# An adaLN block on one core: the lower mask and weight rows loaded, masked and turned earlier, the second modulation's columns half a step later

**Profiler page.** How to read it: one execution, slowest core, us unless ns; L and a number is a source line. 1 busy time by engine, 2 the same in 40 slices (tenths; PEclk the granted TensorE clock), 3 DMA queues, 4 the chain that set the end, 5 groups by cost and what they waited for, 6 DMA issues and landing times.

```text
span 1164.1 us, 13047 instructions
## 1 busy us (share of the span) xinstructions
PE 1126.4 (97%) x4789; PEld 529.6 (45%) x4789; DVE 650.3 (56%) x829; ACT 395.7 (34%) x715; POOL 340.9 (29%) x348
## 2 busy tenths in 40 slices
PE   5989999999999989999999999999999999999998
PEld 3544544545444434444444444444444444444444
DVE  4879957766675776867666666564432222222222
ACT  0322036656463444544544545443330000000000
POOL 1133327457644433434443334331110000000000
PEclk9989899999999999999999999999999999999999
DMA  9993221335344356655555556421744433434320
GB/s 346 401 341 86 73 70 40 108 91 172 135 163 127 94 132 186 175 136 137 148 148 138 147 140 150 109 64 37 271 154 153 148 136 128 151 113 151 103 103 37
DMA packets 88736, 167.10 MB, mean 144 GB/s; under 512 B 18592, under 2 KB 53152, under 8 KB 85984
## 3 DMA queue, kind: packets, MB, share of 16 engines
q1 hardware_dynamic: 77168, 125.88, 34.5%
q0 software_dynamic: 11504, 40.38, 11.7%
HBM read 117.47 MB, written 48.76 MB: 143 GB/s over the span
## 4 chain that ended last, share of the span: by engine, by line
PE 78%; DVE 9%; DMA 4%; SPq 3%; issue 2%; ACT 2%; POOL 1%; DVEq 1%; POOLq 0%; ACTq 0%
PE pA L1108 26%; PE pA L977 13%; PE pA L1204 12%; PE pB L1108 12%; PE pB L1204 12%; DVE work L1321 3%; DMA work<-in_L_wmod 2%; PE pB L966 2%; DMA work<-in_L_ffn_up_w 1%; DVE work L1484 1%; SPq L461 1%; ACT work L757 1%; SPq L482 1%; SPq L451 1%; DVE work L1319 1%
## 5 line engine op out<-in xcount | busy, mean ns | idle before, releaser
L1108 PE MATMUL pA<-work 128*128 128x512 f16 x1680 | 380.0, 381 | 7.8 <-ACT work L877 4.5
L1108 PEld LDWEIGHTS pA<-work 128*128 128x128 f16 x1680 | 164.7, 98 | 209.1 <-ACT work L877 6.4
L977 PE MATMUL pA<-work 128*128 128x512 f32 x512 | 229.5, 604 | 2.8 <-ACT work L779 1.1
L1108 PE MATMUL pB<-work 128*128 128x512 f16 x752 | 176.8, 380 | 1.5 <-DVE work L1484 1.5
L977 PEld LDWEIGHTS pA<-work 128*128 128x128 f32 x512 | 97.3, 194 | 118.1 <-issue 114.7
L1204 PE MATMUL pA<-work 128*128 128x512 f16 x672 | 147.6, 379 | 0.0
L700 POOL DMA_DIRECT2D h_scratch<-work x84 | 64.4, 766 | 276.7 <-DVE work L1498 276.5
L877 ACT ACTIVATE work<-pA 128x512 f32<-128x512 f32 x126 | 75.0, 595 | 188.2 <-PE pA L1108 188.0
L1204 PE MATMUL pB<-work 128*128 128x512 f16 x630 | 138.4, 379 | 0.0
L1498 DVE SCALAR_TENSOR_TENSOR work<-work 128x512 f16<-128x512 f16 x84 | 69.5, 828 | 104.1 <-ACT work L883 104.1
L757 ACT ACTIVATE work<-pB,small 128x128 f32<-128x128 f32 x256 | 92.3, 477 | 84.2 <-PE pB L966 77.7
(11 more groups left out here) (134 smaller groups left out, 937.2 us busy)
## 6 DMA issues: line engine op xcount, KB each, us to landing
work<-h_scratch SPq DMA_DIRECT2D x16, 1376.0 KB, 6.0
h_scratch<-work POOLq DMA_DIRECT2D x84, 256.0 KB, 3.3
work<-in_L_wmod SPq DMA_DIRECT2D x10, 2048.0 KB, 17.7
work<-in_L_ffn_gate_w SPq DMA_DIRECT2D x84, 128.0 KB, 3.7
work<-in_L_ffn_up_w SPq DMA_DIRECT2D x84, 128.0 KB, 3.7
work<-in_L_ffn_down_w SPq DMA_DIRECT2D x96, 112.0 KB, 2.6
work<-in_L_attn_data SPq DMA_DIRECT2D x16, 512.0 KB, 4.4
x_scratch<-work POOLq DMA_DIRECT2D x16, 512.0 KB, 5.6
```

Source lines behind the costliest of these rows:

```text
L977: last = pe.matmul(pA[:, 2 * par(t) + h, :], hT1[par(t)][:, c, :], wT[:, c, h * H:(h + 1) * H], start=(c == 0), stop=(c == KT - 1))
L1108: last = pe.matmul(ps, w[:, m, c], bc[b][:, mv_, s, c], start=begin, stop=(i == n - 1 and c == KT // 2 - 1 and s == 1), skip_group_check=True)
```

**Timings so far.**

- median of 3 runs: 1166.69 us (1166.21 to 1168.19)
- the profiled execution: time, span: 1165.9 us, 1164.1 us
- busy PE (TensorE) / DVE (VectorE) / ACT (ScalarE) / POOL (GpSimd): 97% / 56% / 34% / 29%
- granted TensorE clock, 46.5 to 62 us / 62 to 68.5 us / 135 to 156 us: 0.94 / 0.61 / 0.76
- DMA moved, 10 to 46.5 / 46.5 to 62 / 62 to 68.5 / 74 to 111 us: 393 / 406 / 386 / 186 GB/s
- first matmul of `attend(5, 1)` starts at: 155.66 us, after 1.05 us of waiting for VectorE's copy of the bounds (L1391)

**Reference program.**

```
mod = (silu(c) @ wmod).reshape(1, 6, 1, 1024)         # wmod 1024 x 6144
sa, ca, ga, sb, cb, gb = mod[:, 0..5]
ga, gb = sign * max(|.|, 0.25)                        # both gates clamped
h = layernorm(x) * (1 + ca) + sa                      # x 2048 x 1024
bm = mask.reshape(32, 32, 32, 32).sum(axis=(1, 3)) > 0
w = weight * bm per 32x32 block                       # 1024 x 1024
x = x + ga * (h @ w.T + bias)
h = layernorm(x) * (1 + cb) + sb
g, u = (h @ (gate_w*gate_s).T), (h @ (up_w*up_s).T)   # int32 weights, 2752 wide
x = x + gb * ((silu(g) * u) @ (down_w*down_s).T)
```

**Change tried.** The sync engine queues the lower mask and weight rows right behind the upper ones, then piece 4, the next two tiles, and pieces 5, 6 and 7. VectorE reduces the lower mask and masks the lower weight before it sums piece 4, normalises tile 2 and only then sums piece 5. TensorE totals the lower mask after three of the eight products of `attend(0, 0)`, turns the four lower rows between the products of `attend(1, 0)`, and forms the gate's row after `attend(0, 1)`. The second modulation's columns move from behind `attend(4, 1)` to behind `attend(5, 0)`, the turn of the bounds from `attend(5, 0)` into `attend(5, 1)`, the wait for the bounds' copy to before `attend(6, 0)`; their PSUM places move from bank 3 to bank 0 of pA.

```diff
-        colp2 = pA[:, 3, 0:2 * KT]
-        boundT, boundp = pA[:, 3, P:2 * P], pA[:, 3, 3 * P:3 * P + 4]
+        colp2 = pA[:, 0, 0:2 * KT]
+        boundT, boundp = pA[:, 0, P:2 * P], pA[:, 0, 3 * P:3 * P + 4]
...
                     sp.dma_start(wst[r], w_v[r]).then_inc(w_loaded[r], 16)
-                if g == 0:
-                    load_piece(4)
-                    load_piece(5)
+            load_piece(4)
             for i in range(2):
                 sp.wait_ge(x_copied, i + 1)
                 sp.wait_ge(z_done[0], i + 1)
                 load_x(i + 2)
+            load_piece(5)
             load_piece(6)
             load_piece(7)
...
-                if h == 0:
+                if h == 0 and ks[0] == 0:
...
-            attend(0, 0)
-            attend(1, 0, range(0, 4))
+            attend(0, 0, range(0, 3))
             mask_total_of(1)
-            attend(1, 0, range(4, KT))
+            attend(0, 0, range(3, KT))
+            turn_rows(4)
+            for n in range(5, KT):
+                attend(1, 0, range(2 * n - 10, 2 * n - 8))
+                turn_rows(n)
+            attend(1, 0, range(6, KT))
+            pe.wait_ge(wT_ready, 2 * KT - 4)
+            attend(0, 1)
             pe.wait_ge(mask_bits, 2)
             pe.wait_ge(cols1_ready, 2)
             gate_row(2, rowp[0])
-            for n in range(4, KT):
-                turn_rows(n)
-            pe.wait_ge(wT_ready, 2 * KT - 4)
-            attend(0, 1)
             transpose(0, 2)
             attend(1, 1)
 
             for t in range(2, NT + 1):
+                if t == 6:
+                    pe.wait_ge(bma_copied, 1)
+                if t <= LAST:
+                    attend(t, 0)
                 if t == 5:
-                    attend(t, 0, range(0, 3))
-                    pe.wait_ge(bounds_in, 4)
-                    pe.transpose(boundT[0:4, :], bmx, ident).then_inc(bounds_turned, 1)
-                    attend(t, 0, range(3, 6))
-                    pe.wait_ge(bounds_max, 2)
-                    pe.matmul(boundp, ...).then_inc(bounds_out, 1)
-                    attend(t, 0, range(6, KT))
-                elif t <= LAST:
-                    attend(t, 0)
+                    pe.wait_ge(pair_free, 3)
+                    for v in (3, 4):
+                        columns(v, colp2[:, KT * (v - 3):KT * (v - 2)])
...
                 if t == 5:
-                    pe.wait_ge(bma_copied, 1)
-                if t <= LAST:
+                    attend(t, 1, range(0, 4))
+                    pe.wait_ge(bounds_in, 4)
+                    pe.transpose(boundT[0:4, :], bmx, ident).then_inc(bounds_turned, 1)
+                    attend(t, 1, range(4, 6))
+                    pe.wait_ge(bounds_max, 2)
+                    pe.matmul(boundp, ...).then_inc(bounds_out, 1)
+                    attend(t, 1, range(6, KT))
+                elif t <= LAST:
                     attend(t, 1)
-                if t == 4:
-                    pe.wait_ge(pair_free, 2)
-                    for v in (3, 4):
-                        columns(v, colp2[:, KT * (v - 3):KT * (v - 2)])
...
-            for h in range(2):
-                sum_half(2, h)
             mask_rows_of(1)
+            sum_half(2, 0)
             norm1(2)
+            sum_half(2, 1)
```

More of the change, by code:

```diff
@@ L1071, in _ @@
             for t in range(2, NT + 1):
+                if t == 6:
+                    pe.wait_ge(bma_copied, 1)
+                if t <= LAST:
+                    attend(t, 0)
                 if t == 5:
-                    attend(t, 0, range(0, 3))
-                    pe.wait_ge(bounds_in, 4)
-                    pe.transpose(boundT[0:4, :], bmx, ident).then_inc(bounds_turned, 1)
-                    attend(t, 0, range(3, 6))
-                    pe.wait_ge(bounds_max, 2)
-                    pe.matmul(boundp, one[0:4].to_broadcast([4, P]), bdiag[0:4], start=True, stop=True)\
-                      .then_inc(bounds_out, 1)
-                    attend(t, 0, range(6, KT))
-                elif t <= LAST:
-                    attend(t, 0)
+                    pe.wait_ge(pair_free, 3)
+                    for v in (3, 4):
+                        columns(v, colp2[:, KT * (v - 3):KT * (v - 2)])
                 if t <= LAST - 1:
@@ L1090, in _ @@
                 if t == 5:
-                    pe.wait_ge(bma_copied, 1)
-                if t <= LAST:
+                    attend(t, 1, range(0, 4))
[3 more added lines that the diff above has]
+                    pe.wait_ge(bounds_max, 2)
+                    pe.matmul(boundp, one[0:4].to_broadcast([4, P]), bdiag[0:4], start=True, stop=True)\
+                      .then_inc(bounds_out, 1)
+                    attend(t, 1, range(6, KT))
+                elif t <= LAST:
                     attend(t, 1)
-                if t == 4:
-                    pe.wait_ge(pair_free, 2)
-                    for v in (3, 4):
-                        columns(v, colp2[:, KT * (v - 3):KT * (v - 2)])
                 if t in END:
```

**Forecast.** TensorE, busy 97% of the span, was taken to bound the kernel. Gains of 8.0 and 8.2 us, less 3.8 for a grown wait and 1.5 for clock, gave about 11 us: 1155.5 us, range 1151 to 1162.

**Effect.** Run time stayed within half a per cent, down by 0.18%.

Timed beside the kernel before, 22 runs of each, the changed kernel took 1165.39 us (1163.08 to 1167.28) against 1167.36 us: ratio 0.9982, 95% interval 0.9974 to 0.9989. It is faster by 2.0 us, not by 11. Its profiled execution took 1163.08 us, with a span of 1161.2 us: it was the fastest of the 22.

A forecast was written before the change was run, and what follows sets the result against it.

The forecast's parts named there:

- The early waits: TensorE before and after the lower mask's total: waits of 4.85 and 1.06 us and about 2.1 us of clock go, 8.0 us.
- The step that failed: VectorE before normalising tile 3: loses its 3.90 us wait, moves up only about 4.3 us while TensorE moves up 8.0.
- TensorE's wait at the transposes of tile 4: Transposes of 111.86 us: the wait of 0.74 us grows to about 4.5, giving back 3.8 us.
- VectorE's wait of 3.90 us for TensorE's transposes: Before VectorE normalises tile 3: from there it works without a gap to the columns, so it moves up about 4.3 us.
- the start of the mask's sums: VectorE's reduction of the masks, expected from about 44.5 us, so that TensorE's early waits go.
- The low clock after the wait: TensorE after the grown wait at the transposes of 111.86 us: the clock falls again, charged with 1 to 2 us.
- The columns: Columns half a step later: about 2.7 us wait, 1.7 slow columns, 2.8 clock and 1.05 bounds wait go, 8.2 us.
- The way to the other side: Gate's second piece lands some 10 us late, TensorE waits at the gate's row, clock falls: 1172 us; slower given 0.06.

**Why 2 us came of a forecast of 11.**

**The main cause.** Reordering mask, weight and pieces takes TensorE's early waits away, but between 80 and 145 us TensorE can go no faster than VectorE hands it normalised tiles, and VectorE came no earlier. That shows where VectorE's chain of work ends: the residual of tile 4, behind the last sum, starts 100.5 us after the second columns (those of the first modulation's scale, at 39.57 us before) with only the reordering in place, and 100.6 us before. With only the reordering the kernel took 1167.1 us, the same as before (ratio 1.0001); with only the second modulation's columns and the bounds moved it took 1160.7 us (0.9943), which is less than the 1165.4 us of both together. All of the gain is the later columns', and with them in place the reordering costs 4.7 us. What kept VectorE back was in part GpSimd: its two additions of the bias now held up VectorE's next two instructions by 4.27 us, and with the additions cut to 8 columns the changed kernel took 1158.0 us instead of 1165.4.

**The early waits.** The prediction took 8.0 us of waiting and slow clock out of TensorE's stretch from 57 to 74 us. Against the trace it was read from, that held nearly: counted from the second columns, the second product of tile 1 (`attend(1, 1)`) ends 6.5 us earlier in the changed kernel (ScalarE starts to clear it at 85.20 - 41.54, against 89.69 - 39.57 before), although the transposes of the upper weight rows took 6.65 instead of 3.87 us in this execution. But that trace had a bad stretch there. In the three other kernels with the old order the wait for the lower mask was 3.6 us, not 4.85, and the eight matmuls behind it took 4.8 to 5.0 us, not 5.76. So some 2 of the 8 us belonged to one execution and not to the kernel.

**The step that failed: that VectorE moves up by about 4.3 us.** In the profiled execution it moved back. The first row behind the two long ones, the addition for tile 0's residual, started at 88.76 us instead of 85.48, and TensorE's wait at the transposes of tile 4 (step 3 of the products) grew from 0.74 to 8.50 us, not to 4.5. Counted from the second columns, to be free of where an execution stands by then, that row starts 47.2 us behind them, against 45.9 before and 44.8 with only the later columns; with tile 4 normalised earlier, and the same order up to there, it starts at 44.8 too. So VectorE stayed where it was, and fell back where the upper rows were turned slowly.

I counted VectorE's wait of 3.90 us for TensorE's transposes as time to be had. It covered something. When the gate is ready, GpSimd starts two additions of the bias over 1024 columns; before, they ran for most of that wait. With the wait gone VectorE's next two instructions, which normalise tile 3 and multiply tile 0's product by the gate, fall beside them and take 2.93 and 3.37 us. With the additions cut to 8 columns the same two take 0.81 and 1.22 us: a hold-up of 4.27 us, the size of the move that I had forecast. Part of it was paid in the old order already, where the first of the two took 1.39 and 2.44 us in two executions. The cut took 7.4 us from the changed kernel and 0.1 us from the kernel with only the later columns. The rows do not add up to that difference: the wait at the transposes of tile 4 fell by 4.27 us, but more matmuls ran slowly behind it, so that TensorE's stretch up to 190 us became only 1.4 us shorter; 2.4 us came from the upper rows' transposes at full clock, and the rest lies behind 190 us, which the change does not touch, and in intervals of up to 3 us. Without the additions the reordering does bring the end of VectorE's chain forward, from 98.0 to 95.3 us after the second columns; with them it went from 99.4 to 101.9. The Trainium skill, on its page "SBUF — State Buffer" under "Who interferes with whom", says that a VectorE instruction with two SBUF inputs contends with a GpSimd instruction that reads SBUF, and calls what they contend for an exclusive lock. The multiplication by the gate has two such inputs, and the trace agrees: 3.37 us beside the additions, 1.22 without.

The reordering also gave VectorE a wait that it did not have. The gate's row now follows the second product of tile 0 on TensorE, and VectorE waited for it 1.17 to 1.19 us in all four reordered kernels. That goes far to explain why even without the additions VectorE moved up by less than 3 us and not by 4.3: its next row after the two starts 43.3 us after the second columns with only the later columns, and 40.6 us with the reordering.

The other part of VectorE's lag, 3.5 us at the start of the mask's sums (48.01 against 44.5 us), arose in code that the change does not touch: the transposes of the upper rows began at 43.71 us, not 41.38, and they ran slowly. They took 3.87 us in all four profiles with the old order, and 3.87, 3.87, 5.35 and 6.65 us in the four with the new one. One kernel's code gave both, so the order alone does not decide it; whether it makes the slow case likelier is open.

**The low clock after the wait.** I charged 1 to 2 us. After 8.50 us of standing still, the sixteen transposes took 3.36 us, against 1.97 us in the kernel with only the later columns, where the wait was 1.79 us: 1.4 us, as charged. Elsewhere it was more. With waits of 3.28, 4.23 and 8.49 us the transposes took 3.68, 3.67 and 3.68 us, and the 32 matmuls behind them 15.13, 14.85 and 14.55 us instead of 13.90: 2.9, 2.6 and 2.4 us. After none of the short waits at that place (0.16 to 1.79 us) did either grow.

**The columns.** The forecast was 8.2 us for the columns and bounds. Alone they gave 6.4 us: the right mechanism, some 2 us less in time. The rows show the full sum once: from the transposes of tile 4 to those at the end of step 7, near 190 us, the execution with only the later columns took 75.7 us, against 84.4 before. The 2.67 us wait, the 1.05 us wait for the bounds and most of the low clock behind them are gone; the columns themselves, 5.4 us in two parts before (1.84 and 3.54), take 3.63.

**What the order of one normalisation is worth.** With tile 4 normalised before the sum of piece 7, not behind it, the changed kernel took 1161.75 us, 3.6 us less. Its one wait became three that add up to 5.45 us, but the matmuls at a low clock behind them took back what that saved: in the two profiled executions the stretch from the transposes in step 2 to those at the end of step 7 is no shorter (101.0 against 100.4 us). So the gain stands in the times, and its place is not shown.

**The way to the other side** that I named, the gate's second piece landing late, did not come about: its sum began at 68.81 us with no wait for it, and on TensorE the gate's row followed the products without one.

**What stays open.** The 4.7 us that the reordering costs are only in part placed. In the profiled executions with and without it, both with the later columns, the second modulation's columns start 105.2 and 101.3 us after the second columns: 3.9 us, of which 2.5 are VectorE's chain standing later and 1.4 the slow transposes behind the long wait. The 2.5 us were not there (0.1 us) in the execution with tile 4 normalised earlier, whose upper rows were turned at full clock. How often the changed kernel turns them slowly is not known. A kernel with the additions moved to another time, rather than cut, was not tried.

**What to carry to other kernels.**

Before counting an engine's wait as time that a change can win, look at what the other engines do during it: work that hid in the wait may hold up the next instructions once it is gone. Read the size of a wait or of a slow stretch from more than one execution. When the bounding engine is brought forward, follow the engine that feeds it to the point where it next has slack; only the feeder's shift there reaches the end. Try the parts of a change alone: here one half was worth three times the whole.

**What the runs showed of the hardware.**

- VectorE beside GpSimd's addition of two SBUF tiles: normalising 128x1024 float32 took 2.93 us instead of 0.81, multiplying two such tiles 3.37 us instead of 1.22. Three executions of three kernels with this order gave the same figures (2.93, 2.93 and 2.94; 3.37 each time), so this is order, not chance.
- The granted clock of TensorE differs between executions in the same code at the same place. In the stretch from 22 to 30 us it was 1.00 in one profile and 0.70 to 0.80 in the seven others; 32 transposes took 3.87 us in six of the eight, 5.35 and 6.65 us in the other two. One profile alone can so shift a place by 2 to 3 us. Runs of one kernel spread over 4 to 6 us; that the clock is the reason was not shown.
- A shorter wait of TensorE was not cheaper in low clock afterwards: 2.9 and 2.6 us behind waits of 3.28 and 4.23 us, 1.4 and 2.4 us behind waits of 8.50 and 8.49 us.
- From the transposes near 190 us to the end the eight profiled executions took 966.3 to 968.9 us, in code that none of the edits touches.
